# Cross-attention keys: their place in the batch, turned keys by a shuffle in PSUM, first maxima products on 128 rows

## The diff under test

The side work of all three layers has one order now: keys stand in slots 3, 6 and 8 (before, they stood in 6, 8 and 10 in layer 1, with R in 7, 9 and 11, and in 6, 8 and 11 in layers 2 and 3). Layer 1 no longer projects turned keys: VectorE multiplies the projected keys by the cosines, permutes their partitions in place in PSUM, and multiplies them by the sines; a signal is waited for between the three. The first 21 M products of each layer contract all 128 rows; before, six in seven of them contracted the 64 rows that hold their heads. The stacking transfers of a batch's keys wait for the scores of the batch two before.

```diff
+TURN = [8 * (i // DH) + (i + DH // 2) % DH for i in range(32)]
...
-def side_work(rotary):
-    tail = ("MMK", "MMR", "MMK", "R", "TTK", "R") if rotary else ("MMK", "MM", "MMK", "", "TT", "K")
-    slots = [list(s) for s in ("MMV", "MMM", "MMV", "MMM", "MMV", "MMM") + tail]
+def side_work():
+    slots = [list(s) for s in ("MMV", "MMM", "MMV", "MMK", "MMV", "MMM", "MMK", "MMM", "MMK", "", "TT", "")]
...
                     sp.wait_ge(kl_ready, n.count(CH, CH))
+                    if n.base >= 2:
+                        sp.wait_ge(st_sum, n.plus(-2).count(KT, KT))
...
-                dims = slice(0, P) if u == 3 else slice(0, P // 2) if u < 3 else slice(P // 2, P)
+                dims = slice(0, P) if u == 3 or whole else slice(0, P // 2) if u < 3 else slice(P // 2, P)
...
-                    if layer == 1:
-                        if k == 2:
-                            pe.wait_ge(k_read, n.count(2 * CH, 2))
-                        project_keys(layer, n, k, k, "R", 2 + k % 2)
...
-                    max_scores(layer, n, i, i)
+                    max_scores(layer, n, i, i, whole=True)
...
-                for k, (kind, done) in enumerate((("K", k_sum), ("R", r_sum))):
-                    dve.wait_ge(done, n.count(CH, i + 1))
-                    tt(krot[k][:, cols], ps[:, banks[kind], 0:NC], ropek[:, k * NK + i * NC:k * NK + (i + 1) * NC], ALU.mult).then_inc(k_read, 1)
+                dve.wait_ge(k_sum, n.count(CH, i + 1))
+                cos, sin = (ropek[:, k * NK + i * NC:k * NK + (i + 1) * NC] for k in range(2))
+                tt(krot[0][:, cols], ps[:, bank, 0:NC], cos, ALU.mult).then_inc(k_read, 1)
+                dve.wait_ge(k_read, n.count(2 * CH, 2 * i + 1))
+                nc.vector.stream_shuffle(ps[:, bank, 0:NC], ps[:, bank, 0:NC], TURN).then_inc(k_turned, 1)
+                dve.wait_ge(k_turned, n.count(CH, i + 1))
+                tt(krot[1][:, cols], ps[:, bank, 0:NC], sin, ALU.mult).then_inc(k_read, 1)
```

More of the change, by code:

```diff
@@ L58 @@
     ("mod", 6 * P), ("mod_b", 6), ("sa_q", P), ("sa_k", P), ("sa_v", P), ("sa_qr", P), ("sa_kr", P), ("sa_o", P),
-    ("ca_q", P), ("ca_qr", P), ("ca_k", P), ("ca_kr", P), ("ca_v", P), ("ca_o", P),
+    ("ca_q", P), ("ca_qr", P), ("ca_k", P), ("ca_v", P), ("ca_o", P),
     ("ca_q3", NST * 96), ("ca_q3r", NST * 96), ("f1", FF * P), ("f1_b", FF), ("f2", FF * P), ("f2_b", 1),
@@ L129, in side_work @@
     return slots, [before[r] for r in range(RING)], length
-SIDE = [None, side_work(True), side_work(False), side_work(False)]
+SIDE = [None, side_work(), side_work(), side_work()]
 class Steps:
@@ L188, in pixart_kernel @@
         val = [sb(f"val{e}", [KP, KT, VW]) for e in range(2)]
-        kvh = sb("kvh", [P, 3 * P], F16)
-        kvl = sb("kvl", [P, 3 * P], F16)
+        kvh = sb("kvh", [P, 2 * P], F16)
+        kvl = sb("kvl", [P, 2 * P], F16)
         krot = [sb(f"krot{i}", [P, NK]) for i in range(2)]
@@ L291, in pixart_kernel @@
             "q_sum", "q_read", "q3_high", "q3_ready", "qdh_ready", "qdst_ready"))
-        k_sum, r_sum, k_read, kh_ready, kl_ready, v_sum, v_read = map(sem, (
-            "k_sum", "r_sum", "k_read", "kh_ready", "kl_ready", "v_sum", "v_read"))
-        k_raw = sem("k_raw")
+        k_sum, k_read, kh_ready, kl_ready, v_sum, v_read = map(sem, (
+            "k_sum", "k_read", "kh_ready", "kl_ready", "v_sum", "v_read"))
+        k_raw, k_turned = sem("k_raw"), sem("k_turned")
         ctx32_loaded = [sem(f"ctx32_loaded{e}") for e in range(2)]
@@ L694, in wait_ring, with project_keys @@
                 elif layer == 1:
-                    pe.wait_ge(k_read, g.plus(2).count(2 * CH, 2 * i + (2 if kind == "R" else 1)))
+                    pe.wait_ge(k_read, g.plus(2).count(2 * CH, 2 * i + 2))
                 else:
                     k_gone(layer, g.plus(2), i)
[L699 to L703, removed]
+            def project_keys(layer, n, i, r):
+                if i == 0:
                     pe.wait_ge(ctx_split, n.count(1, 1))
@@ L706, in project_keys @@
                 e = n.parity
-                split_product(ps[:, at_bank, 0:NC], (kvh[:, at:at + P], kvl[:, at:at + P]),
-                              (ctxh[e][:, cols], ctxl[e][:, cols])).then_inc(r_sum if kind == "R" else k_sum, 1)
+                split_product(ps[:, ring(r), 0:NC], (kvh[:, 0:P], kvl[:, 0:P]),
+                              (ctxh[e][:, cols], ctxl[e][:, cols])).then_inc(k_sum, 1)
             def project_values(layer, n, p, r):
-                at = 2 * P if layer == 1 else P
                 e = n.parity
@@ L716, in project_values, with max_scores @@
                     last = split_product(ps[0:KP, ring(r), t * P:(t + 1) * P], (ctxh[e][:, cols], ctxl[e][:, cols]),
-                                         (kvh[:, at:at + P], kvl[:, at:at + P]))
+                                         (kvh[:, P:2 * P], kvl[:, P:2 * P]))
                 last.then_inc(v_sum, 1)
-            def max_scores(layer, n, i, r):
+            def max_scores(layer, n, i, r, whole=False):
                 chunk, u = MAXIMA[i]
@@ L739, in side_piece @@
             def side_piece(layer, g, kind, i, r, held, kinds):
-                if held is None or held[0] in kinds:
-                    wait_ring(layer, g, r, held)
+                while held is not None and held[0] not in kinds:
+                    held = [p[3] for slot in SIDE[layer][0] for p in slot if p[:2] == held][0]
+                wait_ring(layer, g, r, held)
                 if kind == "M":
@@ L748, in side_piece @@
                 else:
-                    project_keys(layer, g.plus(2), i, r, kind)
+                    project_keys(layer, g.plus(2), i, r)
             def score_tile(layer, g, kt):
@@ L1356, in take_keys @@
                 first = n.base % NB < 2
-                banks = {k: (2 + i % 2 if k == "R" else 8 - RING + i) if first else 8 - RING + r % RING for s in SIDE[layer][0] for k, ii, r, _ in s if ii == i}
+                bank = 8 - RING + (i if first else [p[2] for s in SIDE[layer][0] for p in s if p[:2] == ("K", i)][0] % RING)
                 if layer > 1 and not first:
@@ L1362, in take_keys @@
                     dve.wait_ge(kh_ready, n.count(CH, i + 1))
-                    stt(kl[n.parity][:, cols], ps[:, banks["K"], 0:NC], w(layer, "ca_kb"), kh[n.parity][:, cols], ALU.add, ALU.subtract).then_inc(kl_ready, 1)
+                    stt(kl[n.parity][:, cols], ps[:, bank, 0:NC], w(layer, "ca_kb"), kh[n.parity][:, cols], ALU.add, ALU.subtract).then_inc(kl_ready, 1)
                     return
@@ L1607, in _ @@
                 first = WS[layer][0]["ca_k"][0]
-                n = (3 if layer == 1 else 2) * P
+                n = 2 * P
                 weights = wt[layer][:, first:first + n]
@@ L1766, in _layouts @@
         "sa_qr": _turned(qkv[:, :P]), "sa_kr": _turned(qkv[:, P:2 * P]), "sa_o": t(o + "sa_out_w").T,
-        "ca_q": t(o + "q_w").T, "ca_qr": _turned(t(o + "q_w").T), "ca_k": t(o + "k_w").T, "ca_kr": _turned(t(o + "k_w").T),
+        "ca_q": t(o + "q_w").T, "ca_qr": _turned(t(o + "q_w").T), "ca_k": t(o + "k_w").T,
         "ca_v": t(o + "v_w").T, "ca_o": t(o + "ca_out_w").T,
```

## The program it belongs to

```python
def _rope(t):
    ...
    t1, t2 = (t[..., :half], t[..., half:])
    return jnp.concatenate([t1 * cos - t2 * sin, t2 * cos + t1 * sin], axis=-1)
...
k = _rope((context @ k_w.T).reshape(B, L_ctx, N_HEADS, HEAD_DIM))   # layer 1
v = (context @ v_w.T).reshape(B, L_ctx, N_HEADS, HEAD_DIM)
...
scores = jnp.einsum('bqhd,bkhd->bhqk', q, k) * scale
w = jax.nn.softmax(scores, axis=-1)
out = jnp.einsum('bhqk,bkhd->bqhd', w, v)
```

## Baseline

| what | before |
|---|---|
| time, median of 3 | 1010.37 us (1009.37 to 1011.29) |
| profiled execution, own time | 1011.64 us |
| its span | 1009.8 us |
| TensorE (PE) busy | 865.2 us, 86% |
| VectorE (DVE) busy | 619.6 us, 61% |
| ScalarE (ACT) busy | 480.3 us, 48% |
| GpSimd (POOL) busy | 466.0 us, 46% |
| chain that ended last | PE 58%, DVE 31% |
| first line of that chain | DVE partmax L1376, 17% |

### Profiler output for the unedited kernel

How to read it: one execution, slowest core, us unless ns; L and a number is a source line. 1 busy time by engine, 2 the same in 40 slices (tenths; PEclk the granted TensorE clock), 3 DMA queues, 4 the chain that set the end, 5 groups by cost and what they waited for, 6 DMA issues and landing times.

```text
span 1009.8 us, 22957 instructions
## 1 busy us (share of the span) xinstructions
PE 865.2 (86%) x9792; PEld 531.0 (53%) x9792; DVE 619.6 (61%) x1155; ACT 480.3 (48%) x682; POOL 466.0 (46%) x352
## 2 busy tenths in 40 slices
PE   3766778797799999998898999999879699999996
PEld 1445544453266666664443666666444246666663
DVE  5767637656777766742657666675254666667642
ACT  1243533250255555564632666665444236666652
POOL 4625323475647777730434556663024225666400
PEclk9967778999699999999996999999888869999998
DMA  5555434010202332260102142226010112232200
GB/s 163 226 148 166 134 134 154 11 36 10 67 2 77 80 83 52 49 213 5 47 12 65 40 116 79 48 59 213 12 47 1 46 32 78 78 78 66 68 11 10
DMA packets 33165, 76.14 MB, mean 75 GB/s; under 512 B 5576, under 2 KB 17960, under 8 KB 32424
## 3 DMA queue, kind: packets, MB, share of 16 engines
q1 hardware_dynamic: 31912, 68.53, 24.1%
q0 software_dynamic: 1152, 6.14, 1.6%
HBM read 40.64 MB, written 6.37 MB: 47 GB/s over the span
## 4 chain that ended last, share of the span: by engine, by line
PE 58%; DVE 31%; ACT 4%; DMA 3%; issue 3%; DVEq 0%; SPq 0%
DVE partmax L1376 17%; PE ps L772 9%; PE ps L433 6%; PE ps L761 5%; PE ps L435 4%; PE ps L434 4%; PE ps L729 4%; DMA val<-in_ctxN 3%; PE ps L776 3%; PE ps L789 2%; PE ps L556 2%; PE ps L874 2%; PE ps L608 1%; PE ps L736 1%; PE ps L617 1%
## 5 line engine op out<-in xcount | busy, mean ns | idle before, releaser
L1376 DVE TENSOR_REDUCE partmax<-ps 128x1 f32<-128x500 f32 x504 | 305.8, 670 | 94.6 <-PE ps L729 94.6
L1075 ACT ACTIVATE probT<-ps 125x896 f32<-125x896 f32 x288 | 249.0, 915 | 172.7 <-PE ps L761 172.5
L729 PE MATMUL ps<-kh,qsh 64*128 64x500 f16 (+1 forms) x504 | 151.2, 407 | 13.9 <-DVE partmax L1376 13.3
L761 PE MATMUL ps<-qdst,kst 97*125 97x224 f16 x1152 | 139.5, 265 | 3.8 <-issue 3.5
L761 PEld LDWEIGHTS ps<-qdst,kst 97*125 97x125 f16 x1152 | 122.6, 139 | 24.4 <-issue 10.6
L772 PE MATMUL ps<-probT,val 125*32 125x168 f32 x2304 | 129.5, 313 | 0.4
L729 PEld LDWEIGHTS ps<-kh,qsh 64*128 64x128 f16 (+1 forms) x504 | 37.4, 94 | 95.4 <-DVE partmax L1376 56.7
L776 PE MATMUL ps<-probT,val 125*32 125x56 f32 x2304 | 85.7, 213 | 0.0
L1627 POOL TENSOR_TENSOR qsl<-mask,ql 128x896 f16<-128x896 f16 x24 | 45.8, 1909 | 83.1 <-ACT probT L1014 83.1
L776 PEld LDWEIGHTS ps<-probT,val 125*32 125x32 f32 x2304 | 78.4, 110 | 7.1
L1599 POOL CAST kh<-krot 128x500 f16<-128x500 f32 x36 | 21.6, 599 | 120.0 <-ACT krot L1051 120.0
(11 more groups left out here) (274 smaller groups left out, 1515.8 us busy)
## 6 DMA issues: line engine op xcount, KB each, us to landing
ctx<-in_ctxT SPq DMA_DIRECT2D x24, 750.0 KB, 5.5
kst<-kh SPq DMA_DIRECT2D x192, 93.8 KB, 2.2
kst<-kl SPq DMA_DIRECT2D x96, 93.8 KB, 2.2
val<-in_ctxN SPq DMA_DIRECT2D x8, 750.0 KB
normed_context<-ropek POOLq DMA_DIRECT2D x8, 750.0 KB, 4.5
ctx<-normed_context SPq DMA_DIRECT2D x8, 750.0 KB, 4.3
wb<-in_w SPq DMA_DIRECT2D x1, 2053.5 KB, 15.6
wa<-in_w SPq DMA_DIRECT2D x1, 1932.0 KB, 11.1
```

The source lines that it names most:

```text
L729: mm(ps[:, ring(r), 0:NC], rows, kh[n.parity][dims, chunk * NC:(chunk + 1) * NC], start=True, stop=True).then_inc(m_sum, 1)
L761: last = mm(ps[0:KP, 2 * (kt % 2) + j // 2, (j % 2) * GQ:(j % 2 + 1) * GQ], kst[e][:, j, kt * KP:(kt + 1) * KP], qdst[e][:, j, :, :].rearr ...
L1075: A(probT[:, kt % PTS, :].rearrange("p (s c) -> p s c", s=2), ps[0:KP, 2 * (kt % 2):2 * (kt % 2) + 2, 0:2 * GQ], ACT.Exp, scale=SCALE).the ...
L1376: nc.vector.tensor_reduce(partmax[:, u * CH + chunk:u * CH + chunk + 1], ps[:, 8 - RING + r % RING, 0:NC], AX.X, ALU.max).then_inc(m_read, 1)
```

## Timing with the edit

Run time went up by 0.63%.

The changed kernel takes 1013.67 us in the median of 20 runs (1009.08 to 1020.21) against 1010.07 us for the kernel before (1000.95 to 1013.83). The ratio is 1.0063, with a 95% interval of 1.0044 to 1.0083: slower by about 6 us.

The account below looks back on a forecast made before the run. TensorE bounded layer 1's batch before, VectorE would after; -10 us there, +2 at the start, -3 in layers 2 and 3, -3 from clock make -14 us: 996.5 us, range 984 to 1008 us.

Parts of the forecast that it names:

- 2.2 us of projections: Layer 1's cross-attention, TensorE: three key projections at 0.74 us leave each of six full batches, 2.2 us a batch.
- a better spread of the keys: Layers 2 and 3: a key leaves slot 11 for slots where TensorE already waits, 0.25 us a batch, -3 us over twelve.
- full rows: First maxima of three layers: if they keep the clock up, up to 10 us come back; 3 us counted.
- the start: Ahead of layer 1's cross-attention: the first two batches' keys wait on the longer VectorE sequence, +2 us.
- The duration of the shuffle: VectorE, layer 1 keys: priced like the multiply, 0.675 us, plus 0.1 us for waits; about 2.1 us a key piece.
- the layer 1 batch: Full cross-attention batch in layer 1: VectorE-bound at about 22.8 us, 1.6 us shorter, so -10 us over six.
- the sum: VectorE, slots 0 to 8 of layer 1: 14.1 us of maxima, 4.3 us of keys, about 1.3 us outstanding; 17 us.
- starvation: Layer 1 batch: about 1 us allowed for VectorE starved at the value pieces.
- that end: Layer 1 batch's end: 0.74 us for the last key and about 3.9 us of sums, scores and turning.

## Looking back

### Why the prediction was wrong

Forecast was a kernel faster by 14 us, 996.5 us with a range of 984 to 1008 us; measured were 1013.67 us, slower by about 6 us. The forecast said that TensorE loses 2.2 us of projections in each full batch of layer 1, that VectorE then bounds the batch at 22.8 us, that layers 2 and 3 gain 3 us by a better spread of the keys, that full rows return 3 us of clock, and that the start costs 2 us.

**The main cause: the new places of the keys, in layer 1 together with the shuffle.** With the keys in slots 6, 8 and 11 again and everything else of the change kept, the kernel took 1006.56 us, 0.9967 of before, against 1.0063 for the full change. By these two ratios the places cost 0.96%, about 10 us, and undo a gain of about 3 us that the rest brings. With the new places kept and the turned product put back for the shuffle, it took 1009.93 us, 0.9996 of before: the shuffle costs about 7 us where the keys now stand. The two amounts are not to be added, as each holds what the two parts cost only together. The traces with the old and the new places show where it goes: the seven batches of layer 1 took 163.21 us with the old places and 172.13 us with the new, those of layer 2 148.09 and 149.98 us, those of layer 3 148.10 and 150.00 us, 12.7 us in all. Of layer 1's 8.9 us, 4.5 us come from three periods in which the clock fell to half.

**The duration of the shuffle was right, and the work removed nearly so.** A shuffle of 128x500 elements takes 0.682 us (forecast 0.675), a key's three passes 2.1 us. The Trainium skill, "VectorE: DVE Perf Modes", section "The perf-mode tier table", says that this operation exists in its slowest mode only; the trace agrees with that, as it takes as long as a plain multiply of the same elements in PSUM (0.678 us). TensorE's work per batch fell by 2.05 us, from 23.02 to 20.97 us (forecast 2.2).

**The step that failed is the layer 1 batch, 24.62 us for 22.8 forecast.** VectorE was to bound the batch: the forecast summed its work over slots 0 to 8 and allowed 1 us for starvation. It doesn't bound it, as it is idle for 5.35 of the 24.62 us. From the first maxima product of a batch to its third key it takes 354.46 - 335.55 = 18.91 us, where the sum had 18.0; from there to the next batch's first maxima product 360.17 - 354.46 = 5.71 us, where it had 4.6. The first of these was missed by 2.6 us rather than 0.9: the sum counted 21 maxima at 0.67 us each, while they can follow one another every 0.59 us (21 in 12.37 us), 1.7 us less in all. Two things were left out.

- A ring of three banks passes pieces in order. A key holds its bank for its three passes, and the third piece behind it, whatever engine reads it, waits for that bank. TensorE waits 1.34 us at a values product and 1.17 us at a maxima product for a key. VectorE works on the key meanwhile, but behind the first of these waits it runs dry for 1.05 us, until TensorE has made up the values product. Without the shuffle these waits are 0.49 and 0.31 us and the period is 22.91 us. In a sum of busy time this can't be seen: neither TensorE nor VectorE is full.
- The end of the batch is a chain of its own: the last maxima, their turning on TensorE in slot 10, the copy of the turned row by ScalarE, and the next batch's first scores, which need that row. Before, the third key and its turned product stood in slots 10 and 11, behind the turning, and hid the copy; now the key stands ahead of the turning and slot 11 is empty. TensorE waits 0.41 us, until the copy has ended, and then 0.33 us for an exponential that ScalarE could start only behind it. Both stay when the shuffle is left out. VectorE has nothing to do from the end of the third key to the next maxima product, 2.74 us in each batch. The forecast priced that end by TensorE's work alone.

So neither part alone does the damage in layer 1. With the product for turned keys the new places change little, 24.41 to 24.33 us. With the shuffle they cost 0.84 us, 23.78 to 24.62 us. The shuffle with keys in slots 6, 8 and 11 saves 0.63 us a batch against before; in the new places it costs 0.29 us against the product. (The third key stood in slot 10 before and in slot 11 there; that step was not tried by itself.) Of the 1.6 us a batch that were forecast only this 0.63 was to be had in the old places: there a key that VectorE takes at a batch's end makes the next batch's maxima wait (0.80 us).

**Half clock makes up most of layer 1's growth against before.** At full clock a period is only 0.2 us longer than before. But the changed kernel has three periods in layer 1 in which the clock fell to half: two full batches of 26.1 and 26.2 us for 24.62, and the last, shorter one of 22.3 us for 20.9. These are 4.5 of the 5.3 us by which layer 1's seven batches grew. In one of them TensorE was busy for 0.83 of 2 us between 376 and 378 us; the granted clock fell in the window behind it (0.75) and was 0.50, 1.2 GHz, from 380 to 382 us. The run on 64 rows had two such periods, the run with the product for the first two batches' keys one, and the run with the third key back in slot 11 four. Behind the first batch, none stood in layer 1 before, with the old places, with the product throughout, or without the shuffle. So they came only where the shuffle met the new places, and how many came differed from execution to execution. The Trainium skill, "TensorE: Matmul & The Clock Gate", section "A second HAM failure mode: psum-queue depth-cycling", describes a kernel whose short idle times between groups of matmuls, from cycling through PSUM banks, make the clock fall and rise again. The falls and rises in this trace fit it; that the waits for a key's bank are what lowers the clock was not tried by itself.

**Layers 2 and 3 grew by 0.35 us a batch where a gain of 0.25 us was forecast.** They have no shuffle. The period is 21.30 us before and with the old places, and 21.65 us in the changed kernel and all four others with its layout. With only the third key put back into slot 11 it fell to 20.90 us. The forecast had its gain from emptying slot 11. That is what costs, 0.75 us a batch: in slot 8 the third key stands between the last maxima and their turning, and no longer hides the copy of the turned row. Moving the first two keys forward, from slots 6 and 8 to 3 and 6, is worth 0.4 us. From the last reduction of the maxima to the next batch's scores it takes 606.84 - 603.74 = 3.10 us, and 609.69 - 607.40 = 2.29 us with that key in slot 11.

**Full rows gave nothing, where 3 us were counted.** The 21 first maxima of layer 1 take 12.37 us on VectorE on 64 rows and on 128, with a granted clock of 0.50 over 4 us of them in both, and the two kernels' ratios to before are 1.0056 and 1.0063.

**The start was priced at 2 us, and that was about right.** The profiled start took 8.5 us more than before, but 5.7 us of it are self-attention, 25.66 us for 20.00, with batches at half clock. That is not due to the change: with the same code it took 19.96 us in the run on 64 rows, and 25.59 us in the run that had no shuffle ahead of it. The run on 64 rows is the one to compare, as it has the short form too: from the first multiply of the first batch's keys to the first maxima of self-attention it took 18.68 us for 17.19, and from self-attention's last maxima to the end of the cross-attention's first maxima 49.26 us for 48.77, together 2.0 us more.

**What adds up and what doesn't.** The stretch from layer 2's end to layer 3's first maxima took 122.44 us before and 115.25 us after, with no part of the change in it but the full rows, which were shown to do nothing, and the wait of the transfers; the six other runs took 115.1 to 118.5 us. Such swings between executions are why the stretches in which the change acts, and not the spans, carry this account: layer 1's batches +5.3 us (forecast -10), layer 2's +1.8 us and layer 3's +1.9 us against the old places (forecast -3 together), the rows 0 (forecast -3). Their sum, 9 us, and 11 us with the start, lies above the measured 6 us. With the product for the shuffle the growth of layers 2 and 3 stands in the trace too (149.98 and 150.03 us), and yet the kernel's time was that of before. What gives back the difference stays open; one profile of each kernel doesn't average the clock's swings.

### What to carry to other kernels

Before work moves from one engine to another inside a shared ring of buffers, ask how long each piece holds its buffer, not only how busy the new engine gets: three passes over one bank out of three stopped TensorE at the third piece behind it, and then VectorE for want of that piece. Leave side work where it hides a chain from one turn of a loop to the next; a slot emptied behind such a chain lays it open, and the freed time is lost there. And check a move against every engine in the loop: one key moved back was right for two layers and cost over 1.8 us a batch in the third, by a GpSimd chain that no longer fitted.

### What the runs showed of the hardware that was not expected

- A partition shuffle within PSUM, in place, 128x500 in float32, takes 0.682 us, as long as a multiply, and its mask load 0.01 us. With a signal waited for between them, the passes over a key start 0.71 to 0.72 us apart; without a wait, two multiplies of a key start 0.60 us apart.
- Maxima reductions of 128x500 show 0.67 us each, but follow one another every 0.59 us: 21 in 12.37 us. Counted by their durations they come to 14.1 us, 1.7 us too much.
- The same code runs self-attention in 20.0 or 25.7 us, at a mean granted clock of 0.91 or 0.80; that is as large as the effect that was looked for.
